# Second attention with half-height row tiles, another order of its side work, and TensorE identity runs in the waits

**Trace summary.** How to read it: one execution, slowest core, us unless ns; L and a number is a source line. 1 busy time by engine, 2 the same in 40 slices (tenths; PEclk the granted TensorE clock), 3 DMA queues, 4 the chain that set the end, 5 groups by cost and what they waited for, 6 DMA issues and landing times.

```text
span 480.9 us, 7585 instructions
## 1 busy us (share of the span) xinstructions
PE 396.8 (83%) x2630; PEld 251.1 (52%) x2630; DVE 367.7 (76%) x754; ACT 328.2 (68%) x470; POOL 138.7 (29%) x120
## 2 busy tenths in 40 slices
PE   2999899399999829926979978999999998749954
PEld 2888788245444314415767744455655554424344
DVE  3889858657679987997876696878898882466987
ACT  4848488766648866957656667777777778329960
POOL 2111399330007786510211113501110100004626
PEclk9999999789999969977999999999999999759979
DMA  8930101441000000000044102221022000000005
GB/s 258 348 94 0 45 0 41 135 120 41 23 3 0 0 0 1 0 0 1 7 124 134 44 23 60 52 67 52 20 63 65 1 0 1 0 0 1 1 1 175
DMA packets 35071, 24.08 MB, mean 50 GB/s; under 512 B 3552, under 2 KB 34400, under 8 KB 34912
## 3 DMA queue, kind: packets, MB, share of 16 engines
q1 hardware_dynamic: 34464, 23.67, 16.5%
q10 hardware_dynamic: 576, 0.00, 0.1%
HBM read 17.37 MB, written 6.29 MB: 49 GB/s over the span
## 4 chain that ended last, share of the span: by engine, by line
PE 47%; DVE 32%; ACT 9%; issue 7%; DMA 2%; SPq 1%; POOL 1%; DVEq 0%; ACTq 0%; POOLq 0%
PE PS L1465 9%; PE PS L1606 6%; PE PS L1557 5%; DVE GU L796 5%; PE PS L1594 4%; PE PS L1534 4%; PE PS L1627 3%; PE PS L1333 3%; PE PS L1379 3%; PE PS L1361 2%; DVE gmx L950 2%; DVE gmx L701 2%; DVE gmx L711 2%; DVE GU L753 2%; DVE GU L706 2%
## 5 line engine op out<-in xcount | busy, mean ns | idle before, releaser
L796 DVE TENSOR_REDUCE GU<-PS 128x2 f32<-128x512 f32 x128 | 81.9, 681 | 20.2 <-PE PS L1557 18.9
L1465 PE MATMUL PS<-KQ,W 128*128 128x512 f16 x396 | 92.2, 393 | 4.1 <-ACT GU L1169 2.3
L1256 ACT ACTIVATE GU<-PS 128x512 f32<-128x512 f32 x128 | 73.5, 597 | 24.8 <-PE PS L1594 23.1
L1465 PEld LDWEIGHTS PS<-KQ,W 128*128 128x128 f16 x396 | 39.0, 101 | 53.0 <-issue 6.1
L371 POOL TENSOR_TENSOR brstd<-bvare,half 128x2 f32<-128x2 f32 x16 | 12.0, 747 | 171.5 <-DVE bvare L867 107.4
L1557 PE MATMUL PS<-GU 96*128 96x512 f16 x128 | 46.4, 386 | 13.6 <-DVE GU L796 6.9
L1005 ACT ACTIVATE GU<-PS 128x512 f32<-128x512 f32 (+1 forms) x64 | 40.0, 656 | 23.8 <-PE PS L1465 13.4
L1594 PE MATMUL PS<-GU 128*128 128x256 f16 x256 | 48.3, 273 | 1.9 <-ACT GU L1256 1.5
L1534 PE MATMUL PS<-W,GU 128*128 128x256 f16 x288 | 34.3, 281 | 4.6 <-DVEq L770 4.6
L432 POOL TENSOR_TENSOR GU<-GU 128x1024 int32<-128x1024 int32 x12 | 28.0, 2358 | 32.7 <-DVE GU L706 32.7
L1606 PE MATMUL PS<-GU 128*32 128x256 f32 x512 | 34.1, 385 | 0.0
(11 more groups left out here) (209 smaller groups left out, 857.5 us busy)
## 6 DMA issues: line engine op xcount, KB each, us to landing
GU<-k_scratch SPq DMA_DIRECT2D x48, 64.0 KB, 2.5
GU<-q_scratch SPq DMA_DIRECT2D x24, 128.0 KB, 2.6
k_scratch<-KQ SPq DMA_DIRECT2D x4, 512.0 KB, 5.4
q_scratch<-KQ SPq DMA_DIRECT2D x32, 64.0 KB, 1.7
out<-H SPq DMA_DIRECT2D x16, 128.0 KB, 1.8
GU<-in_ctx SPq DMA_DIRECT2D x4, 256.0 KB, 3.5
GU<-in_mask_BxS_ik SPq DMA_DIRECT2D x1, 1024.0 KB, 7.7
ui<-in_ctx SPq DMA_DIRECT2D x4, 256.0 KB, 6.1
```

The costliest lines, as they stand in the source:

```text
L796: dve.tensor_reduce(NMX[:, c, 2 * u:2 * u + 2], bank(at + c).rearrange("p (e k) -> p e k", e=2), AX.X, ALU.max, negate=True).then_inc(s_(" ...
L1256: act.activation(PT[:, u, e].rearrange("p c q -> p (c q)"), bank(2 + e), ACT.Exp).then_inc(s_("pt_ready"), 1)
L1465: last = mm(out_, W0[:, n, wz, d * 768 + j * P:d * 768 + j * P + P], XT[xz][:, d, TW * c:TW * c + TW], start=(e == 0 and d == 0), stop=(e ...
```

**Timings so far.**

| what | value |
|---|---|
| time, median of 3 runs | 482.15 us (478.93 to 482.18) |
| time of the profiled execution | 482.79 us |
| span of the profiled execution | 480.9 us |
| TensorE busy | 396.8 us (83%) |
| TensorE weight loads busy | 251.1 us (52%) |
| VectorE busy | 367.7 us (76%) |
| ScalarE busy | 328.2 us (68%) |
| GpSimd busy | 138.7 us (29%) |
| granted TensorE clock, mean | 0.931 |
| chain that ended last | TensorE 47%, VectorE 32%, ScalarE 9% |

**Task.**

```python
def reference(x, ctx, mask, ...):
    x = x + tanh(g_xattn[0]) * masked_attention(layernorm(x), ctx, ctx, mask)   # one head of 256
    x = x + tanh(g_ffn[0]) * ffn0(layernorm(x))
    x = x + tanh(g_xattn[1]) * attention16(layernorm(x), ctx, ctx, Wq, ..., bo)
    x = x + tanh(g_ffn[1]) * ffn1(layernorm(x))
    return x

# ffn0: every stage is quantised with a scale from the maximum over the whole tensor
x = act_qdq(x)                        # scale = max|x| / 32767, over all of x
up = act_qdq(x @ lpbq_dequant(w_up).T)
gate = act_qdq(x @ lpbq_dequant(w_gate).T)
sig = fixed_qdq_u16(sigmoid(gate))
gate = act_qdq(gate * sig)
o = act_qdq(gate * up)
return o @ lpbq_dequant(w_down).T

# attention16
scores = einsum('bhqd,bhkd->bhqk', Q, K)
attn = softmax(scores, axis=-1)
out = einsum('bhqk,bhkd->bhqd', attn, V) -> rows x 256
return out @ Wo.T + bo

# ffn1: 8 bits, again with a maximum over the whole tensor ahead of each product
xq = fake_quant(x); h = fake_quant(silu(xq @ Wg.T) * (xq @ Wu.T)); return h @ Wd.T
```

**Modification.**

- Layout: each head has its own row tile. Even heads lie on partitions 0 to 63, odd ones on 64 to 127: 48 rows of terms, and two rows for the high and low part of the maxima. A unit of maxima is one head with two products of 256 columns (before: two heads, one product of 512).
- The rows of maxima go to their place by two small DMA (`load_rows`) from one copy (`copy_rows`) instead of two broadcasts on ScalarE (`place_max`); the cleared halves and the selector rows go.
- Order: maxima run seven units ahead of the scores in every batch, across the batch border; the two output products are apart; the norms of the finished rows move from VectorE to ScalarE; all batches are unrolled.
- Identity runs (`keep_awake`): matmuls on the identity whose result nobody reads, ahead of and behind the `across` steps 1, 5, 6 and 7 and at the end of the second attention.
- First feed-forward: the order of the up maxima, the second up products, the rounding and the output maxima.

```diff
@@ -39,11 +39,11 @@
-AHEAD = (2, 1, 2, 2, 1, 1, 1, 1, 1, 1, 1, 1, 1, 0, 0, 0)
+LEAD = 7
+STACK = 3 * DK
+TERMS = STACK + 2
 FIRST_MAXIMA = ((0, 0), (0, 0), (0, 0), (0, 0), (0, 2), (2, 2), (2, 2), (2, 4))
-ROWS_AT = 13
-PLACE_AT = (13, 14)
-PLACED_BY = 1
+ROWS_AT = 10
...
@@ -56,15 +56,21 @@
 TENSOR_SIDE = {0: ("values 2",), 2: ("values 3",), 4: ("heads 0",), 5: ("heads 1",), 9: ("values 0",), 11: ("turn",),
-               12: ("values 1",), 14: ("out 0", "out 1")}
-SCALAR_SIDE = {2: ("heads",), 11: ("turn",)}
-VECTOR_SIDE = {0: ("add 0",), 2: ("add 1", "stats 0"), 3: ("stats 1",), 5: ("aggregate",), 7: ("variance", "divide"),
-               8: ("scale 0",), 9: ("scale 1",), 12: ("norm 0",), 13: ("norm 1",), 15: ("maximum",)}
...
+               12: ("values 1",), 13: ("out 0",), 15: ("out 1",)}
+SCALAR_SIDE = {2: ("heads",), 8: ("norm 0",), 9: ("norm 1",), 11: ("turn",)}
+VECTOR_SIDE = {1: ("add 0",), 2: ("add 1", "stats 0"), 3: ("stats 1",), 5: ("aggregate", "variance"), 6: ("divide",),
+               7: ("scale 0",), 8: ("scale 1",), 13: ("maximum",)}
...
+def units_at(b, h):
+    first = HEADS * (b + 1)
+    return [first + LEAD + h] if first + LEAD + h < HEADS * B else []
...
@@ -202,7 +207,8 @@
-        KS = gu(3072, 6144, F16).rearrange("p (z u e k) -> p z u e k", z=3, u=PAIRS, e=2)
+        KS = gu(3072, 3072, F16).rearrange("p (z u k) -> p z u k", z=3, u=PAIRS)
+        MT = gu(6144, 128, F16)
...
@@ -326,14 +341,20 @@
-            for b in range(3, B):
+            store_queries(3)
+            store_queries(4)
+            load_rows(0)
+            for b in range(5, B):
                 store_queries(b)
-                sp.wait_ge(s_("q_out"), 64 * (b + 1))
+            load_rows(1)
+            sp.wait_ge(s_("q_out"), 64 * B)
             for b in range(3, B):
                 sp.wait_ge(s_("st_ps"), HEADS * (b - 2))
                 load_keys(b, b % 3)
                 load_queries(b, b % 3)
+                load_rows(b - 1)
+            load_rows(B - 1)
...
@@ -374,6 +390,14 @@
+            def rsqrt_mean(b, p):
+                pool.wait_ge(s_("a_var"), b + 1)
+                pool.tensor_scalar(bnmean[:, p], bmv[:, p, :, 0], -1.0, 1.0, ALU.mult, ALU.mult)
+                pc.step(pool.tensor_tensor(brstd[:, p], bvare[:, p], half[:, 0:QT], ALU.pow))
+                pool.tensor_tensor(bnmr[:, p], bnmean[:, p], brstd[:, p], ALU.mult).then_inc(s_("a_rstd"), 1)
...
@@ -678,7 +705,7 @@
                         vc.step(dve.reciprocal(sc[:, 36:39], sc[:, 14:17]))
                         vc.step(dve.tensor_scalar(sc[:, 40:42], sc[:, 36:38], col(32), None, ALU.mult))
                         vc.step(dve.tensor_scalar(sc[:, 58:60], sc[:, 40:42], 1.0 / Q16, None, ALU.mult))
-                    if (c, k) == (3, 0):
+                    if (c, k) == (2, 3):
                         row_scales()
             dve.wait_ge(s_("g_max"), TC * IC)
             dve.tensor_reduce(col(0), flat(gmx[:, 0:IC, :]), AX.X, ALU.max).then_inc(s_("part_max"), 1)
...
@@ -705,26 +732,32 @@
+            def up_scale():
+                dve.wait_ge(s_("u_max"), UP_PAIRS)
+                dve.tensor_reduce(col(0), gmx[:, IC:2 * IC, 0:2], AX.XY, ALU.max).then_inc(s_("part_max"), 1)
+                scale_of(1)
+                dve.sem_inc(s_("up_scales"), 1)
...
-            up_max(0)
-            up_max(1)
-            for k in range(IC):
+            for j in range(3):
+                up_max(j)
+            for k in range(IC - 1):
                 sigmoid_steps(k)
-                for j in (2 * k + 2, 2 * k + 3):
+                for j in (2 * k + 3, 2 * k + 4):
                     if j < UP_PAIRS:
                         up_max(j)
-                if 0 < k < IC - 1:
+                if k == IC - 2:
+                    up_scale()
+                elif k > 0:
                     m_max(k - 1)
-            dve.wait_ge(s_("u_max"), UP_PAIRS)
-            dve.tensor_reduce(col(0), gmx[:, IC:2 * IC, 0:2], AX.XY, ALU.max).then_inc(s_("part_max"), 1)
-            scale_of(1)
-            dve.sem_inc(s_("up_scales"), 1)
-            m_max(IC - 2)
-            vc.step(m_max(IC - 1))
+            sigmoid_steps(IC - 1)
+            for k in range(IC - 3, IC):
+                last = m_max(k)
+            vc.step(last)
...
@@ -746,12 +779,11 @@
             for k in range(IC):
-                if k > 1:
-                    o_max(k - 2)
+                if k > 0:
+                    o_max(k - 1)
                 dve.wait_ge(s_("mq_ready"), k + 1)
                 dve.wait_ge(s_("ui_ready"), 2 * k + 2)
                 dve.tensor_tensor(GUI[:, k, O_SHARE:T], MQV[k % 2], UI[k][:, O_SHARE:T], ALU.mult).then_inc(s_("o_dve"), 1)
-            o_max(IC - 2)
...
@@ -792,8 +824,9 @@
-                u, c = divmod(n, QT)
-                dve.tensor_reduce(NMX[:, c, 2 * u:2 * u + 2], bank(at + c).rearrange("p (e k) -> p e k", e=2), AX.X, ALU.max, negate=True).then_inc(s_("sm_free"), 1)
+                if n == 0 and b > 0:
+                    dve.wait_ge(s_("mn_ready"), b)
+                dve.tensor_reduce(NMX[:, :, n], bank(at + n % 2).rearrange("p (c k) -> p c k", c=QT), AX.X, ALU.max, negate=True).then_inc(s_("sm_free"), 1)
...
@@ -832,6 +865,14 @@
             max_parts(0)
             batch_variance("q", B - 1, 1)
             query_low(B - 3)
+            for n in range(2):
+                maxima(1, n)
+            query_norm(B - 1)
+            for n in range(2, 4):
+                maxima(1, n)
+            query_low(B - 2)
+            for n in range(4, LEAD):
+                maxima(1, n)
...
@@ -875,37 +916,30 @@
+            def vbody(b, queries=False):
+                p = b % 2
                 for h in range(HEADS):
-                    for _ in range(AHEAD[h] if ahead else 0):
-                        maxima(b + 1, m)
-                        m += 1
-                    if ahead and m == HEADS and AHEAD[h]:
-                        max_parts(b + 1)
+                    for unit in units_at(b, h):
+                        maxima(*divmod(unit, HEADS))
+                        if unit % HEADS == HEADS - 1:
+                            max_parts(unit // HEADS)
...
@@ -1177,16 +1211,13 @@
-            for u in range(3):
+            for u in range(5):
                 round_up(u)
             act.wait_ge(s_("m_scales"), 1)
-            gated(0)
-            round_up(3)
-            for k in range(1, IC):
+            for k in range(IC):
                 gated(k)
-                if k < IC - 1:
-                    round_up(2 * k + 2)
-                    round_up(2 * k + 3)
+                for u in ((5,), (6, 7), (8, 9), (10,), (11,), ())[k]:
+                    round_up(u)
...
@@ -1235,20 +1262,18 @@
             clear_stack(0)
             query_high(0)
             clear_stack(1)
-            act.wait_ge(s_("sel_ready"), 1)
             for b in range(2, B - 1):
                 place_query(b)
                 query_high(b - 1)
                 if b == 2:
                     clear_stack(2)
                     clear_values()
-                elif b < 6:
-                    place_sel(b - 3)
-            def place_max(b, slot, half_, at=6):
+            def copy_rows(b, at=7):
                 act.wait_ge(s_("mt_ps"), b + 1)
-                src = bank16(at)[96:128, 0:S].unsqueeze(1).broadcast_to([32, PAIRS // 2, S])
-                act.activation(QS[96:128, slot, half_ * PAIRS // 2:(half_ + 1) * PAIRS // 2], src, ACT.Copy).then_inc(s_("max_placed"), 1)
+                if b > 0:
+                    act.wait_ge(s_("rows_in"), 32 * b)
+                cp(MT[96:128, :], bank16(at)[96:128, 0:S]).then_inc(s_("mt_sb"), 1)
             def exps(b, u, e):
                 act.wait_ge(s_("pt_free"), PAIRS * b + u + 1)
...
@@ -1263,27 +1288,30 @@
+            def norm(b, c):
+                act.wait_ge(s_("a_rstd"), b + 1)
+                act.activation(H[:, 2 * b + c], X[:, 2 * b + c], ACT.Identity, bias=bnmr[:, b % 2, c:c + 1], scale=brstd[:, b % 2, c:c + 1]).then_inc(s_("an_ready"), 1)
+            def abody(b):
                 for h in range(HEADS):
                     exps(b, h // 2, h % 2)
-                    if queries and h == 1:
-                        query_high(B - 2)
-                    if queries and h == 3:
-                        place_query(B - 1)
-                    if queries and h == 6:
-                        query_high(B - 1)
-                    for what in SCALAR_SIDE.get(h, ()) if tail else ():
-                        side(b - 1, what)
...
-            place_max(0, 0, 0, 5)
-            place_max(0, 0, 1, 5)
-            abody(0, 0, tail=False, queries=True)
-            with act.Fori(0, 2) as i:
-                for z in range(3):
-                    abody(3 * i + z + 1, (z + 1) % 3)
-            abody(7, 1, ahead=False)
+                    if h == ROWS_AT and b + 1 < B:
+                        copy_rows(b + 1)
+                    for what in SCALAR_SIDE.get(h, ()):
```

(177 more changed lines are left out.)

9 lines of the change are left out of this document (removed).

**Predicted.** TensorE, with VectorE close behind, bounds the second attention; VectorE would after the change. Attention -8.5 us, with the low-clock stretches and the new order of maxima and up products, sums to -20.5, discounted to -19: 463 us, range 454 to 474.

**After the run.** The edit saved 1.0% of the run time.

The changed kernel took 480.04 us (median of 12 executions, 472.66 to 482.85), the kernel before, on the same chip, 480.62 us (median of 12). The ratio is 0.9896 with a 95% interval of 0.9855 to 0.9938: about 1% faster, where 4% was forecast.

A forecast was written before the change was run, and what follows sets the result against it.

The forecast's parts named there:

- If row tiles gain the same, 3 us of TensorE go: Second attention: half-height row tiles overlap as column tiles do, taking 3 us of TensorE's work off each batch.
- VectorE becomes the limit at 14.2 us: Second attention: without two norms VectorE limits a batch at 13.5 us, about 14.2 with gaps, saving 1.9 us each.
- The new order: Second attention's batches: VectorE loses two norms of 0.41 us each; no other effect of the order was priced.
- Seven maxima ahead of batch 0 give back 2 us: Before the second attention's first batch: the maxima run ahead there cost about 2 us of the attention's gain.
- The identity runs, identity products in TensorE's waits, bring 10.5 us: Low-clock stretches: some 5 us around the global maximum, 3 after the first, 2 before down products, 0.5 at the last.
- The first feed-forward's order brings 1.5 us: First feed-forward: the new order of maxima and second up products brings perhaps 1.5 us.
- The other side, 488 us from tiles that do not overlap: Second attention: 256 more matmuls and weight loads load TensorE, identity runs delay work; about 488 us; slower by over 1%: 0.05.

**Why the forecast of 463 us was wrong.**

The forecast took 19 us off the 482 us; between the medians of twelve executions each, 0.6 us came. **The main cause of that outcome is the granted clock in the second attention.** Products of 48 and 50 rows for the scores and their maxima let TensorE's clock fall to 1.2 GHz: in the profiled execution for some 37.5 us of the 125 us between 285 and 410 us, while TensorE was as busy as before. With four identity products of full height (matmuls on the identity matrix whose result nobody reads) added to each batch, 7.7 us of extra work, the clock stayed up but for one short stretch in the first batch, and the time went from 480.04 to 473.44 us. With the products back at full height in the same order the clock never fell there, although TensorE waited more; that kernel took 479.27 us, since its batches were longer for another reason, told below. The twelve executions of the changed kernel go the same way: with a mean clock of 0.962 one took 472.66 us, with 0.940 another took 482.61. Of the 17.0 us between 463 and 480.04 us the clock thus explains 6.6; the other 10.4 us are in the steps below.

Step by step:

- *"If row tiles gain the same, 3 us of TensorE go"*, and a batch falls from 16.07 to 14.2 us. This step failed, in two ways of about the same size. It took the clock in the attention for given, which cost the 6.6 us above. And at full clock a batch took 15.67 us, 0.4 us less than before and not 1.9; over the five and a half batches that the forecast counted, that is 8 us that did not come. The tiles overlap, two products starting 0.01 us apart, and this saves 1.95 us of TensorE in a batch instead of 3. But the full-height work between them (normalising the heads, turning, output products) takes 0.98 us more: the change into full height costs 0.09 us, and going back 0.11 to 0.20 us, as the spacing of the starts shows. TensorE also waits 0.58 us more, mostly for VectorE's maxima. The column tiles of the value products, sixteen in a row, were a poor model for runs of two to four.
- *VectorE becomes the limit at 14.2 us.* It did not. At full clock, with four identity products a batch, it is busy 13.96 of 16 us; in the changed kernel it waits 24.5 us in all for the products of the maxima.
- *The new order* was priced only by the norms taken from VectorE. At full height, with the maxima placed by ScalarE as before the change, a batch takes 17.30 us against 16.07. Of those 1.23 us, 0.95 are waits, nearly all for ScalarE's copy ahead of the output products, which stands behind its two broadcasts of the maxima; the changed kernel has a copy of 0.38 us there instead. What the order alone costs stays open, since no run has it with the smaller copy at full height.
- *Seven maxima ahead of batch 0 give back 2 us.* Mis-sized. With the identity products in the waits alone, on the kernel before, the way from the first down product to the first exponential was 59.2 us; at full height with the new order it was 63.5, with the tiles 66.9. The new preparation costs 4.3 us and the tiled form 3.4 us more. These are single profiled executions: in the tiled one TensorE waited 2.76 us for the DMA of the queries and its clock was low for a few us behind that wait, against 0.5 us at full height; with the same preparation in the kernel with four more identity products a batch it waited 1.4 us, and the way took 65.6 us.
- *The identity runs, identity products in TensorE's waits, bring 10.5 us.* The mechanism was right, the size was not: alone they brought 5.0 us between medians. The parts that showed in its profile were 2.0 us (first gate product to the last), 4.6 (down products to the first exponential), 2.1 and 0.6 (tail and global maximum). The first gate product came 1.0 us later and the exponentials took 1.7 us longer than before.
- *The first feed-forward's order brings 1.5 us.* More: from the first gate product to the output scale 113.0 us passed, 116.4 with the identity products alone, so about 3.4 us.
- *The other side, 488 us from tiles that do not overlap.* They overlap; still the change without its identity runs took 484.5 us, slower than the kernel before, with a mean clock of 0.92 in the second attention where it was 1.00.

The parts hang together: the tiles and the orders without the identity runs took 3.6 us more than the kernel before, the identity runs alone 5.0 us less; that adds up to -1.4 us, and the two together measured -0.6. The loss of the attention hid a good front.

The Trainium skill, "TensorE: Matmul & The Clock Gate", What's actually happening, says that a hardware block sets the clock "based on how busy the PE has been recently". The traces agree where TensorE idles: before the change it was busy 2.21 of the 4 us from 412 to 416 us, behind the last batch, and the clock then fell to 0.50. They differ where it works at half height: with the identity products cut to 48 rows the clock fell while TensorE worked without a gap, and was 0.50 in a stretch where it was busy 6.50 of 6.50 us; there the measurement decides.

**What to carry to other kernels.**

Packing small products into row tiles halves the rows that each one uses, and in this kernel that let TensorE's clock fall: after such a change look at the granted clock of the stretch, window by window, before anything else, since the busy share does not show it. Price a tile not by its overlap alone but by the changes to and from full height (0.09 us in and 0.11 to 0.20 us out here); keeping tiled products together in longer runs would pay fewer of them, which no run here tried. Identity products belong in waits and need full height (with 48 rows they brought nothing: 486.48 us against 484.5 without them); and when several parts are changed together, try each alone, as here a part worth 5 us carried one that cost 3.6.

**What the runs showed of the hardware that was not expected.**

- Products of 48 rows by 512 columns, back to back and with no idle time, did not hold the clock: it fell from 1.00 to 0.50 while they ran, and fifteen took 6.58 us, against 3.40 us with 128 rows.
- Adding 7.7 us of full-height work to the second attention, where TensorE is the busiest engine, made the kernel 6.6 us faster between medians (480.04 to 473.44 us).
- Products of different row tiles start within 0.01 us of each other (322.86 and 322.87 us) although the program issues both of one tile ahead of those of the other.
- With half-height work the same program spread over 10 us from one execution to the next (472.66 to 482.85 us), over 2.0 us with the products at full height (478.29 to 480.29 us), and over 2.2 us with half height and four full-height products a batch (472.71 to 474.87 us). The kernel before, at full height without identity products, spread over 4.4 us.
